# VectorE's order in a graph layer: the second chunk's maxima move behind the index write

**Profile.** How to read it: one execution, slowest core, us unless ns; L and a number is a source line. 1 busy time by engine, 2 the same in 40 slices (tenths; PEclk the granted TensorE clock), 3 DMA queues, 4 the chain that set the end, 5 groups by cost and what they waited for, 6 DMA issues and landing times.

```text
span 2301.0 us, 49407 instructions
## 1 busy us (share of the span) xinstructions
PE 1926.5 (84%) x17928; PEld 1743.3 (76%) x17928; DVE 1928.8 (84%) x4402; ACT 1519.4 (66%) x1810; POOL 1647.6 (72%) x1538
## 2 busy tenths in 40 slices
PE   5788988888888888888888898888888888888861
PEld 4687877787787877787878787778778777788851
DVE  5777878997889888997889988899889998898865
ACT  5666766767676776675766676677676776767620
POOL 5666666777767777777777777677776777777744
PEclk8999999999999999999999999999999999999985
DMA  5343343444434444434444444334444444443322
GB/s 169 100 135 115 121 133 126 131 150 132 159 123 135 154 127 145 145 128 133 152 129 138 148 131 154 125 128 153 134 141 141 132 139 141 131 142 121 116 69 69
DMA packets 146541, 304.56 MB, mean 132 GB/s; under 512 B 41519, under 2 KB 99684, under 8 KB 129015
## 3 DMA queue, kind: packets, MB, share of 16 engines
q1 hardware_dynamic: 73264, 185.23, 23.5%
q0 software_dynamic: 72960, 115.52, 17.3%
HBM read 371.85 MB, written 17.83 MB: 169 GB/s over the span
## 4 chain that ended last, share of the span: by engine, by line
POOL 54%; issue 26%; DVE 9%; DMA 7%; POOLq 2%; PE 1%; DVEq 0%; ACT 0%; SPq 0%
POOL rows L389 47%; DMA rows<-in_x_dram,idx 6%; POOL list_rows L496 6%; DVE ps_pick L603 3%; DVE rows L616 3%; PE ps_y L1105 1%; POOLq L400 1%; POOLq L408 1%; POOLq L409 1%; PE ps_pick L1059 0%; DMA list_rows<-in_x_dram 0%; DVE idx L824 0%; DVE most_in L822 0%; DVE absent L820 0%; POOL out_dram L507 0%
## 5 line engine op out<-in xcount | busy, mean ns | idle before, releaser
L389 POOL DMA_INDIRECT rows<-in_x_dram,idx x1280 | 1406.6, 1099 | 534.4 <-issue 387.3
L1059 PE MATMUL ps_pick<-xp,pick 128*128 128x256 f32 x8192 | 1091.6, 287 | 96.6 <-DVE rows L616 93.8
L1059 PEld LDWEIGHTS ps_pick<-xp,pick 128*128 128x128 f32 x8192 | 1007.7, 191 | 114.4 <-issue 95.3
L893 ACT ACTIVATE rows<-zeros 128x2560 f32<-128x2560 f32 x128 | 299.9, 2343 | 300.4 <-DVE agg L638 300.2
L603 DVE TENSOR_TENSOR ps_pick<-ps_pick,rows 128x1024 f32<-128x1024 f32 (+1 forms) x256 | 246.3, 962 | 180.1 <-DMA rows<-in_x_dram,idx 164.9
L871 ACT CAST mask<-ps_work 128x1024 f16<-128x1024 bf16 x256 | 256.4, 1002 | 151.6 <-PE ps_work L1005 151.3
L881 ACT ACTIVATE code<-ps_work 128x512 bf16<-128x512 f32 x512 | 277.5, 595 | 118.4 <-PE ps_work L1019 118.0
L616 DVE TENSOR_TENSOR rows<-ps_pick,rows 128x1024 f32<-128x1024 f32 x256 | 309.9, 1211 | 1.2 <-issue 0.5
L1005 PE MATMUL ps_work<-ident_h,sign_sb 128*128 128x128 bf16 x2048 | 158.1, 221 | 130.8 <-DVEq L799 122.5
L496 POOL DMA_INDIRECT list_rows<-in_x_dram,list_idx x200 | 201.2, 1006 | 89.7 <-issue 89.7
L1087 PE MATMUL ps_y<-w_sb,hT 128*128 128x256 f32 x1024 | 258.0, 397 | 0.0
(11 more groups left out here) (132 smaller groups left out, 2631.9 us busy)
## 6 DMA issues: line engine op xcount, KB each, us to landing
adj_sb<-in_adj_dram SPq DMA_DIRECT2D x128, 1024.0 KB
rows<-in_x_dram,idx POOLq DMA_INDIRECT x1280, 2.4
x_sb<-in_x_dram SPq DMA_DIRECT2D x128, 128.0 KB
out_dram<-res SPq DMA_DIRECT2D x128, 128.0 KB
x_piece<-in_x_dram SPq DMA_DIRECT2D x56, 256.0 KB
list_rows<-in_x_dram,list_idx POOLq DMA_INDIRECT x200, 2.8
list_rows<-in_x_dram SPq DMA_DIRECT2D x1, 2048.0 KB, 10.5
w_sb<-in_L_gnn_W_dram SPq DMA_DIRECT2D x1, 512.0 KB, 11.2
```

Of the source, the lines that this page charges most:

```text
L389: pool.indirect_dma_start(out=rows[:, b, k, :], out_offset=None, in_=x_rows, in_offset=bass.IndirectOffsetOnAxis(ap=idx[:, b, k:k + 1], ax ...
L893: act.activation(rows[:, two.p % 2, :, :].rearrange("p k c -> p (k c)"), zeros[:].broadcast_to((P, G * C)), ACT.Copy).then_inc(zeroed, 1)
L1059: last = pe.matmul(ps_pick[c % 2][:, o, :], pick[q][:, k, :], xp[:, three.half, k, part, :], start=(k == blocks[0] and part == 0), stop=(k ...
```

**Old kernel.**

| what | before |
|---|---|
| time, median of 3 runs (lowest to highest) | 2306.28 us (2303.82 to 2307.12) |
| time of the profiled execution | 2302.64 us |
| span of the profiled execution | 2301.0 us |
| TensorE busy (matmuls) | 1926.5 us, 84% |
| VectorE busy | 1928.8 us, 84% |
| ScalarE busy | 1519.4 us, 66% |
| GpSimd busy | 1647.6 us, 72% |
| granted TensorE clock, mean | 0.964 |
| chain that ended last | POOL 54%, issue 26%, DVE 9%, DMA 7%, POOLq 2%, PE 1% |
| GpSimd: gathers of rows (line 389) | 1280 of 1099 ns, 1406.6 us |
| VectorE: first chunk (line 610), idle before it for the DMA of rows | 80.0 us |
| from 600 to 872 us (16 tiles): PE, DVE, ACT, POOL busy | 236.77, 240.14, 190.03, 205.26 us |

**Reference program.**

```python
pri = -jnp.arange(N, dtype=jnp.float32)             # N = 2048
scores = jnp.where(A != 0, pri, neg_inf)            # A: 8 x 2048 x 2048, 0 or 1
vals, idx = jax.lax.top_k(scores, 25)
feats = jax.vmap(lambda x, i: x[i])(X, idx)         # X: 8 x 2048 x 256
feats = jnp.where((vals > neg_inf)[..., None], feats, neg_inf)
agg = feats.max(axis=2)
agg = jnp.where((degree <= 25)[..., None], jnp.maximum(agg, 0.0), agg)
h = jnp.concatenate([X, agg], axis=-1)
out = jax.nn.relu(jnp.einsum('bnf,fo->bno', h, W) + b)
x = _layernorm(x + out)
```

**Modification.** In VectorE's step for each tile, `first_chunk` moves behind the release of the words and the first maximum of the search; `meet` and `next_chunk` of the second chunk move behind the index write; the list work, as before, follows all of it. No instruction is added or dropped.

```diff
                     top_words(two, 0)
                     both = top_words(two, 1)
-                if three:
-                    first_chunk(three)
                 if two:
                     after(both)
                     dve.sem_inc(words_read, 1)
                     first = free(dve.max(out=most_in[:, 0:8], in_=most[:]))
                 if three:
-                    met = meet(three, 1)
+                    first_chunk(three)
                 if two:
                     after(first)
                     replaced = free(dve.match_replace(out=most_left[:], in_to_replace=most_in[:, 0:8], in_values=most[:],
                                                       imm_value=0.0))
                 if ten:
                     inverted = scale_of(ten)
-                if three:
-                    next_chunk(three, 1, met)
                 if two:
                     after(replaced)
                     second = free(dve.max(out=most_in[:, 8:16], in_=most_left[:]))
...
                     dve.scalar_tensor_tensor(out=idx[:, two.p % 2, :], in0=absent[:], scalar=FOUND, in1=most_in[:, 0:G],
                                              op0=ALU.mult, op1=ALU.subtract).then_inc(idx_ready, 1)
+                if three:
+                    next_chunk(three, 1, meet(three, 1))
                 list_work(g, p, half)
```

**After the run.** The kernel now needs 3.3% less time.

| | before | after |
|---|---|---|
| time, median (lowest to highest) | 2305.05 us (2302.97 to 2307.12, 4 runs) | 2228.16 us (2227.62 to 2230.1, 4 runs) |
| span of the profiled execution | 2301.0 us | 2226.0 us |
| VectorE busy | 1928.8 us, 84% | 1955.9 us, 88% |
| GpSimd busy | 1647.6 us, 72% | 1656.0 us, 74% |
| TensorE busy, granted clock | 1926.5 us, 0.964 | 1906.0 us, 0.978 |

The ratio is 0.9668, 95% interval 0.9651 to 0.9685: 77 us, 3.3%, less. The cause is that the index write no longer waits for the landing of the eighth gather and the second chunk's two maxima, so GpSimd, whose ten gathers a tile set the pace, stands still less.

A forecast was written before the change was run, and what follows sets the result against it. GpSimd's ten gathers a tile were taken to set the pace, idling for the index write. Winnable 133 us less 35 us returning as waits for VectorE gave 98, rounded to 96: 2210 us, range 2172 to 2262.

The forecast's parts named there:

- The main cause: GpSimd's wait for the index write: landing (2.71 us) and second chunk's maxima (1.22, 1.12 us) leave its path; wait vanishes if VectorE arrives in time.
- the 133 us: GpSimd's waits for the index write: 146.2 us over 50 tiles, less 13.1 us once while the pipeline fills.
- What comes back as a wait for VectorE: At the index write, GpSimd waits for a late VectorE: 3 to 5 us every sixteen tiles, some 35 us in all.
- the waits fall where no list gathers pad GpSimd's ten: GpSimd's waits come in tiles whose ten gathers have no list gathers among them and take 13 to 14 us.
- The other half of the reason: In tiles where GpSimd waits, VectorE has list work and takes over 16 us, against 13 to 14 for ten gathers.
- The small search steps: VectorE's small search steps run one behind the other with bare gaps, perhaps 0.3 us a tile.
- The way it could have ended slower: Second chunk's release later, TensorE's fourth picks and tile ends slip 1 us, half the tiles pay 0.5 us: 2338 us; slower 0.08.

**Why the prediction was right in its direction and too high in its gain.**

Forecast were 2210 us, 96 us less than before; measured were 2228.16 us, 77 us less and inside the range of 2172 to 2262 us.

**The main cause.** The index write, which starts GpSimd's ten gathers, had waited for the landing of the previous tile's eighth gather (2.71 us) and two maxima of 1.2 us; the change takes these off its path. With the second chunk's two maxima moved alone the kernel took 2224.67 us against 2310.1 us of the kernel before on the same chip, all of the gain; GpSimd's idle time beyond the usual 0.30 us between two gathers fell from 132.2 us to 37.2 us there, and to 38.1 us with the whole change. This step was right, and right in size: 133 us were called winnable and 98 us forecast as won ahead of the gathers of rows, 94.1 us were. That the 133 us meet the 132.2 us is partly luck: they were read from the waits filed under the index write, which contain the usual gap of 0.30 us in each of 49 waits (15 us that can't be won) and lack 13.7 us that the profile files under "issue". The granted TensorE clock rose from 0.964 to 0.978, but it doesn't order the times: in the profiled executions the second chunk's move alone had 0.969 and a span of 2226.6 us, the first chunk's move alone 0.970 and 2286.7 us.

**The other part.** Releasing the words before the first chunk's maximum relieves TensorE (its wait for it falls from 122.5 to 52.4 us), and the prediction gave it nothing. Made alone it took the kernel to 2288.7 us against 2310.1, ratio 0.9908; with the other part it added nothing that was measured.

**What comes back as a wait for VectorE.** Some 35 us were forecast, 3 to 5 us for every sixteen tiles, and 38.1 us stayed. The sum was right partly by luck: only 20.4 us of it lie behind tile 21, 3.1 us for every sixteen tiles, and 17.7 us ahead of the first gather of tile 21, which the prediction, taking the waits for a pattern of the steady state, hadn't priced. Before the change, too, this start had held 64.4 of the 132.2 us, and 48 of the 75 us of span came from it. That the waits fall where no list gathers pad GpSimd's ten held: 35.2 of the 38.1 us. The other half of the reason, VectorE's list work, is in part refuted and in part open. At the place where it recurs every sixteen tiles VectorE was busy 32.47 of 34.36 us in the case measured, so it is VectorE that is late there. But with the list search cut to 64 of its 2048 columns, which took 126 us of VectorE's busy time away, 34.6 us still stayed, so the search alone isn't the reason. The rest of the list's work, 2.7 us of VectorE's time between the two index writes at that place, was never taken out, and whether the wait would go with it isn't shown. And 12.9 us of the 38.1 us fall in tiles 1 to 20, before the list's search has begun, when VectorE has next to nothing of the list but its flags and spots beside its ordinary work.

**What it cost.** The sum left out GpSimd's other work, and this is the term that failed: 98 us were to be the whole gain, and the idle time won was to reach the end undiminished. GpSimd's instructions took 9.5 us longer, most of it under VectorE's list maxima (line 738), which held up its DMAs for 16.5 us instead of 8.3, and it waited 8.6 us more ahead of its list instructions: 18 us that turn the 94 us of idle time won into the 75 us of span. With the list search cut, the second of these fell from 10.7 to 0.7 us: now that GpSimd runs ahead, VectorE writes the list's indices too late for it, which hadn't mattered while GpSimd waited for `idx` in any case.

**The small search steps.** Run one behind the other, they were to cost VectorE 0.3 us a tile. Its busy time rose by 27 us and an idle time of 19.0 us appeared ahead of the first small maximum, together 0.36 us a tile. Another 13.1 us appeared ahead of the second chunk's last maximum, which now stands right behind the one before it (14.3 us idle instead of 1.2), so the new order costs 0.46 us a tile. Most of it fell in slack: VectorE's waits for the gathered rows fell by 121 us. What it costs in the tiles in which VectorE is late wasn't tested.

**The way it could have ended slower.** The second chunk's release was to come later, and TensorE's picks to wait longer for it. The move of the second chunk alone didn't do that: the wait fell from 93.8 to 48.4 us. It grew with the move of the first chunk alone (142.4 us), and a little with the whole change (108.6 us), which was 77 us faster all the same.

**What to carry to other kernels.**

When an engine writes what starts the slowest producer, put that write ahead of whatever waits for this producer's previous delivery; the gain is the time the producer stands still, tile by tile, not the length of the path removed. Count the producer's gaps from its timeline, split by phase: here half of the waiting lay in the first sixth of the tiles. And once the producer runs ahead, look at its other inputs, which become late without a change of their own.

**What the runs showed of the hardware.**

GpSimd's indirect DMAs take longer while certain VectorE instructions run. The conversion of `code` (bf16) into the picks (line 586) ran 128 times, and in both kernels each of the 128 lies over an indirect DMA that took longer than 1.05 us, where 1.00 us is usual. With the other instructions of the table it is many of the occurrences, not all: 105 of 128 for line 580 and 22 of 40 for line 738 in the changed kernel. One case of the changed kernel, GpSimd and then VectorE:

```profile
1120.61 1.00 POOL L389 DMA_INDIRECT rows<-in_x_dram,idx  x1 [0.30 <-issue]
1121.92 1.87 POOL L389 DMA_INDIRECT rows<-in_x_dram,idx  x1 [0.30 <-issue]
```

```profile
1122.44 1.23 DVE L586 TENSOR_SCALAR pick<-code 128x2048 fp32r<-128x2048 bf16 x1
```

The gather ends 0.12 us behind the conversion, at 1123.79 and 1123.67 us. Each DMA of more than 1.05 us was put down to the VectorE instruction of this kind that overlaps it most, and its time beyond 1.00 us summed:

| VectorE instruction over the DMA | before, us | after, us |
|---|---|---|
| line 586, bf16 to fp32r | 79.7 | 80.2 |
| line 580, bf16 to f16 | 20.8 | 20.9 |
| line 738, maximum of two SBUF operands (list) | 8.3 | 16.5 |
| line 713, scores of the list, two SBUF operands | 8.7 | 9.9 |
| line 622, difference of two SBUF operands | 8.2 | 8.7 |
| other | 1.0 | 2.0 |
| all | 126.7 | 138.2 |

The maxima that read one operand from PSUM are not of this kind: of the 194 gathers of rows in the changed kernel that overlap a first chunk's maximum (line 610) and none of these lines, the longest took 1.01 us. Most of what GpSimd's instructions grew by, 8.2 us, is line 738, under which the list's DMAs now fall. In the changed kernel, the load of listed nodes' rows and the maximum that lies over it:

```profile
1096.29 1.77 POOL L486 DMA_INDIRECT list_x<-in_x_dram,list_row  x1 [0.30 <-issue]
```

```profile
1095.98 1.22 DVE L738 TENSOR_TENSOR list_rows<-list_rows 128x1024 f32<-128x1024 f32 x1
```

The Trainium skill, page "SBUF — State Buffer", section "SBUF: two separate sides", says that VectorE and GpSimd share a pair of ports, locked for a whole instruction: by VectorE in a 2-port performance mode against any of GpSimd's instructions, and by VectorE with two SBUF inputs against one that reads SBUF. By that rule, the trace fits if the two conversions (lines 586 and 580) run in such a mode and if these DMAs, whose indices lie in SBUF, count as reading it; no run here shows either by itself.
